# A recommender kernel's tail: ten dummy matmuls ahead of layer 2 removed, two small VectorE instructions exchanged

## The chip, the cores and the metric

The kernel runs on one core of a Trainium2 chip. The metric is the device time of one execution in microseconds (us). Engines are called by the names of the profile: PE (TensorE, matmuls), PEld (its weight loads), DVE (VectorE), ACT (ScalarE), POOL (GpSimd) and SP (the DMA queue of SyncE). L926 is line 926 of the kernel.

## The reference, cut to what matters

A batch of 1024 rows, 26 sparse fields and 13 dense values passes through an embedding lookup, two factorisation terms (fm1, fm2) and a two-layer network with BatchNorm over the batch after each layer:

```python
dnn = A.reshape(1024, 26 * 26 * 16)                    # gathered embeddings
dnn = dnn + relu(X_dense @ dense_W.T + dense_b)
h = relu(_bn(dnn @ W1.T + b1, g1, beta1))              # 256 features
h = relu(_bn(h @ W2.T + b2, g2, beta2))                # 128 features
out = h @ Wout.T + bout
return sigmoid(fm1 + fm2 + out)

def _bn(x, g, b):
    m, v = mean(x, axis=0), var(x, axis=0)
    return (x - m) * rsqrt(v + 1e-5) * g + b
```

## The kernel before, in words

Features lie on the partitions and the batch along the free dimension, so that BatchNorm's mean and variance are sums along a row. Layer 1 walks over K = 10816 in tiles of 128 rows and two halves of the batch (512 columns each); each unit turns gathered rows round on PE, adds the dense part, splits the values into a high and a low part and multiplies three terms into four PSUM banks, `acc[t][g]`: h tile t (128 of the 256 features) and batch half g. That takes the first 330 us or so and isn't touched.

The tail follows when `acc` is complete. There is no scheduler: each engine has its own program, written out in order, and waits on semaphores.

- **DVE** takes the statistics of `acc[0]` (L755), aggregates them (L759), and runs `normalise(0)`, which makes a scale (column 5 of the small tile `bn`) and a shift (column 6) for each feature. Then it does the same for h tile 1. `normalise` reads the square root of the variance that ACT has made meanwhile (L555), takes its reciprocal (L742), multiplies it by gamma (into column 1), forms the correction of one Newton step from the reciprocal (into column 3), and joins the two: (column 3 + 1.5) times column 1 (L746). `link(ins)` makes an instruction raise a semaphore, for which DVE then waits before its next instruction; an instruction without it is followed at once.
- **ACT** applies scale, shift and Relu to the banks (L569) and writes h1, in pieces: four of 256 columns for h tile 0; for h tile 1 two of 128 and two of 256 columns, and the last 256 columns are made by DVE (L771, L772). The second piece of 256 waits for DVE's piece.
- **PE** multiplies h1 by W2 (`layer2`, L926) into four PSUM tiles `l2ps[0]` to `l2ps[3]` of 256 columns each (quarters of the batch; in the profile `xps`): first h tile 0 for all quarters, as ACT's pieces arrive, then the eight small products of fm1's dense part (L935), then h tile 1 in the order piece 0, piece 1 (together quarter 0), DVE's quarter 3, quarter 1, quarter 2. Between L935 and the second h tile stand ten matmuls of `stay_warm` (L794, called at L937): they multiply parts of the identity matrix into the free bank `acc[0][1]`, and no instruction reads what they write. Another 18 of them stand behind layer 2 (L952), ahead of the last products (L959).
- **DVE** takes the statistics of each quarter when its product is complete (L775), aggregates (L777), runs `normalise(2)`, and writes its share of h2 (L783, L785); **ACT** writes the rest (L576). PE multiplies h2 by Wout (L959), ACT applies the Sigmoid (L579), and SP writes the result out (L378).

In the profile h1 and h2 appear as `kept`, a tile whose room they take over, and W2 as `w`.

Of the kernel before, what the change touches and what calls it, by code (L numbers as in the profile page):

```python
# [175 lines left out]
def recommender(nc, table, w1t, small, d1, xs, params, w2t, parts, out):  # L176
    f32, f32r, bf16, i32 = mybir.dt.float32, mybir.dt.float32r, mybir.dt.bfloat16, mybir.dt.int32
    ALU = mybir.AluOpType
# [4 lines left out]
    with ctx:  # L183
        def sb(name, shape, dt):
            return ctx.enter_context(nc.sbuf_tensor(name, shape, dt))

        def pb(name, shape, dt):
            return ctx.enter_context(nc.psum_tensor(name, shape, dt))
# [29 lines left out]
        bn = sb("bn", [P, 8, NHT + 1], f32)  # L218
# [18 lines left out]
        def combos(of_):  # L237

            at, _, n = parts_at[of_]
            return room(at, n * SPLIT_K // 2).bitcast(bf16).rearrange("p (n i j r) -> p n i j r", i=PARTS, j=PARTS, r=DR)  # L240
# [20 lines left out]
        acc = [[pb(f"acc{t}{g}", [P, HB], f32) for g in range(2)] for t in range(NHT)]  # L261
# [320 lines left out]
        def _(dve):  # L582
            steps = [0]

            def link(ins):

                steps[0] += 1
                ins.then_inc(step_done, 1)
                dve.wait_ge(step_done, steps[0])
# [140 lines left out]
            def normalise(t, bias, g, beta):  # L730


                c = slice(t, t + 1)
                raw_mean, var = mv[:, t, 0:1], mv[:, t, 1:2]
                bias, g, beta = (par[:, at:at + 1] for at in (bias, g, beta))
                nc.vector.tensor_scalar(bn[:, 4, c], var, EPS, -0.5, ALU.add, ALU.mult)

                link(nc.vector.tensor_tensor(bn[:, 0, c], raw_mean, bias, ALU.add))
                nc.vector.tensor_tensor(bn[:, 7, c], bias, bn[:, 0, c], ALU.subtract)
                dve.wait_ge(std_done, t + 1)  # L740

                link(nc.vector.reciprocal(bn[:, 2, c], bn[:, 1, c]))  # L742
                nc.vector.tensor_tensor(bn[:, 1, c], bn[:, 2, c], g, ALU.mult)
                link(nc.vector.scalar_tensor_tensor(out=bn[:, 3, c], in0=bn[:, 4, c], scalar=bn[:, 2, c], in1=bn[:, 2, c],
                                                    op0=ALU.mult, op1=ALU.mult))
                link(nc.vector.scalar_tensor_tensor(out=bn[:, 5, c], in0=bn[:, 3, c], scalar=1.5, in1=bn[:, 1, c],  # L746
                                                    op0=ALU.add, op1=ALU.mult))
                nc.vector.scalar_tensor_tensor(out=bn[:, 6, c], in0=bn[:, 7, c], scalar=bn[:, 5, c], in1=beta,
                                               op0=ALU.mult, op1=ALU.add).then_inc(norm_done, 1)
# [9 lines left out]
            nc.vector.bn_aggr(mv[:, 0, :], stats[:, 0, 0:2, :]).then_inc(aggr_done, 1)  # L759
            dve.wait_ge(aggr_done, 1)  # L760
            normalise(0, C_B1, C_G1, C_BETA1)
            statistics(1, 0)
            link(statistics(1, 1))
            nc.vector.bn_aggr(mv[:, 1, :], stats[:, 1, 0:2, :]).then_inc(aggr_done, 1)
            dve.wait_ge(aggr_done, 2)
            normalise(1, C_B1 + 1, C_G1 + 1, C_BETA1 + 1)

            dve.wait_ge(norm_done, 2)
# [8 lines left out]
            nc.vector.bn_aggr(mv[:, NHT, :], stats[:, NHT, :, :]).then_inc(aggr_done, 1)  # L777
            dve.wait_ge(aggr_done, NHT + 1)
            normalise(NHT, C_B2, C_G2, C_BETA2)
            dve.wait_ge(norm_done, NHT + 1)  # L780
            for i in range(QB // P):
# [6 lines left out]
        def _(pe):  # L788
            def stay_warm(n, spare):

                for _ in range(n):
                    nc.tensor.matmul(spare[:, 0:2 * P], ident16[:, 0:P], ident16[:, 0:2 * P], start=True, stop=True)  # L794
# [139 lines left out]
            for t in range(NBT):  # L934
                nc.tensor.matmul(logits[:, t:t + 1], xd[0:SPLIT_K, t * P:(t + 1) * P],  # L935
                                 dense[0:SPLIT_K, FM1_COL:FM1_COL + 1], start=(t == 0), stop=False, skip_group_check=True)
            stay_warm(10, acc[0][1])  # L937
            def layer2_act(i):

                pe.wait_ge(h1_done[1], i + 1)  # L940
                return layer2(1, *H1_ACT[1][i])
# [77 lines left out]
```

## Time and profile before

| | us |
|---|---|
| median of three runs | 347.47 |
| lowest and highest run | 347.15, 348.3 |
| the profiled execution | 347.17 |
| its span, from the first to the last instruction | 345.4 |
| mean granted clock of TensorE over the span | 0.997 of full |

The profile is of one execution; times in it count from the span's start, and the 1.8 us beside the span lie around the program. The timeline gives start and duration of instructions, with the idle time ahead and what ended it in brackets; neighbours of one kind are merged into one row with a count. The chain of waits follows the last instruction back to what released it, step by step, so that its pieces add up to the span. A matmul's end is modelled. One product of float32 data by `layer2` shows as two PE records, so that ten records of the second h tile are five products.

### The profile page before, as it was taken

The page shows a single profiled execution, that of the slowest core. Times are in us where ns is not written, and L with a number is a line of the kernel's source. Part 1 is how long each engine was busy: PE and PEld are TensorE (multiplying, and loading weights), DVE is VectorE, ACT ScalarE, POOL GpSimd, SP SyncE. Part 2 cuts the span into 40 slices and gives each one's busy share as a digit, 9 for nine tenths or more (in the row PEclk, how much of TensorE's full clock was granted, in tenths as well). Part 3 has the DMA queues.
Part 4 walks back from the last instruction along what each step waited for, and adds up shares of the span by engine and source line. Part 5 has one row for each costly group of instructions (what it writes and reads, how often), then busy time and mean ns, then how long its engine had stood idle before and what let it go on. Part 6 is the DMA issues. An engine that isn't in the chain of part 4 may idle for free.

```text
span 345.4 us, 7020 instructions
## 1 busy us (share of the span) xinstructions
PE 338.4 (98%) x2160; PEld 281.1 (81%) x2160; DVE 235.0 (68%) x885; ACT 265.6 (77%) x528; POOL 213.6 (62%) x245
## 2 busy tenths in 40 slices
PE   6999999999999999999999999999999999999996
PEld 4688888888888888888888888888888888888865
DVE  4656566766564566665567776787878798778584
ACT  6687888997879879787878868777777777767754
POOL 6777777777777777777656776377777747000100
PEclk9999999999999999999999999999999999999998
DMA  5776777888877777777746667556678958300000
GB/s 152 198 201 196 229 228 207 234 244 281 255 197 199 222 207 187 203 235 195 202 151 184 200 185 222 144 165 206 197 188 191 241 137 161 80 2 2 0 2 0
DMA packets 22411, 59.84 MB, mean 173 GB/s; under 512 B 4936, under 2 KB 5320, under 8 KB 22376
## 3 DMA queue, kind: packets, MB, share of 16 engines
q0 software_dynamic: 13312, 44.42, 48.2%
q1 hardware_dynamic: 8920, 14.98, 13.6%
q8 instruction: 17, 0.28, 0.3%
q14 instruction: 18, 0.15, 0.2%
q10 hardware_dynamic: 144, 0.01, 0.0%
HBM read 58.69 MB, written 0.70 MB: 172 GB/s over the span
## 4 chain that ended last, share of the span: by engine, by line
PE 95%; DVE 2%; DMA 1%; ACT 1%; issue 0%; SPq 0%
PE acc L863 67%; PE xps L817 13%; PE xps L839 12%; PE acc L880 1%; PE xps L926 1%; DMA kept<-small 1%; PE acc L959 1%; DVE stats L775 1%; PE xps L794 0%; DVE stats L755 0%; PE acc L794 0%; DVE xlo L695 0%; ACT xhi L524 0%; ACT kept L569 0%; DVE kept L607 0%
## 5 line engine op out<-in xcount | busy, mean ns | idle before, releaser
L415 POOL DMA_INDIRECT gath<-table,idx x208 | 203.9, 980 | 65.9 <-issue 56.9
L695 DVE TENSOR_TENSOR xlo<-xps,xhi 128x512 fp32r<-128x512 f32 x167 | 115.4, 691 | 96.5 <-ACT xhi L524 94.6
L863 PE MATMUL acc<-xhi,whi 128*128 128x512 f32 x334 | 145.3, 435 | 0.6 <-DVE xlo L695 0.6
L513 ACT ACTIVATE xps<-xps 128x512 f32<-128x512 f32 x170 | 99.4, 586 | 57.0 <-PE xps L817 55.7
L863 PE MATMUL acc<-xlo,whi 128*128 128x512 f32 x334 | 131.3, 393 | 0.0
L863 PE MATMUL acc<-xhi,wlo 128*128 128x512 f32 x334 | 131.2, 393 | 0.0
L524 ACT CAST xhi<-xps 128x512 fp32r<-128x512 f32 x167 | 99.0, 593 | 10.3 <-PE xps L839 10.0
L839 PEld LDWEIGHTS xps<-identr,gathr 128*128 128x128 f32 x624 | 81.8, 141 | 20.7 <-DMA gath<-table,idx 0.8
L817 PE MATMUL xps<-xd,dense 126*128 126x256 bf16 x340 | 90.5, 287 | 0.0
L839 PE MATMUL xps<-identr,gathr 128*128 128x128 f32 x624 | 83.1, 245 | 0.0
L863 PEld LDWEIGHTS acc<-xhi,wlo 128*128 128x128 f32 x334 | 62.7, 188 | 14.3
L863 PEld LDWEIGHTS acc<-xhi,whi 128*128 128x128 f32 x334 | 65.1, 195 | 8.5 <-issue 0.8
L863 PEld LDWEIGHTS acc<-xlo,whi 128*128 128x128 f32 x334 | 63.4, 190 | 7.2
L673 DVE CUSTOM_DVE_ANT_0 product<-gath,kept 128x16 f32<-128x16 f32 (+11 forms) x192 | 48.9, 262 | 0.0
L673 DVE CUSTOM_DVE_ANT_1 product<-gath,kept 128x208 f32<-128x208 f32 x104 | 38.3, 370 | 0.3
L407 POOL TENSOR_TENSOR fm<-fm,gath 128x8 f32<-128x8 f32 x25 | 7.1, 283 | 45.9 <-PE xps L839 39.5
L817 PEld LDWEIGHTS xps<-xd,dense 126*128 126x128 bf16 x340 | 33.2, 98 | 0.7 <-issue 0.5
L701 DVE TENSOR_TENSOR wlo<-wraw,whi 128x512 fp32r<-128x512 f32 x43 | 29.4, 684 | 1.3 <-ACT whi L434 1.3
L434 ACT CAST whi<-wraw 128x512 fp32r<-128x512 f32 x43 | 26.9, 625 | 0.0
L673 DVE DVE_READ_ACCUMULATOR2_ANT fm<- 128x1 f32 x296 | 24.2, 82 | 0.0
L449 ACT COPY kept<-gath 128x832 f32<-128x832 f32 x26 | 23.2, 894 | 0.0
L467 ACT COPY tails<-gath 128x128 f32<-128x128 f32 x48 | 14.8, 308 | 0.0
(82 smaller groups left out, 124.0 us busy)
## 6 DMA issues: line engine op xcount, KB each, us to landing
wraw<-w1t SPq DMA_DIRECT2D x43, 256.0 KB, 3.4
gath<-table,idx POOLq DMA_INDIRECT x208, 3.5
dense<-parts SPq DMA_DIRECT2D x24, 84.0 KB
parts<-dense SPq DMA_DIRECT2D x3, 227.7 KB, 3.6
dense<-d SPq DMA_DIRECT2D x1, 227.9 KB, 4.0
dense<-d SPq DMA_DIRECT2D x1, 227.5 KB, 4.1
kept<-small SPq DMA_DIRECT2D x1, 196.0 KB, 2.6
w<-w2t SPq DMA_DIRECT2D x1, 128.0 KB, 3.9
```

Source lines behind the costliest of these rows:

```text
L415: nc.gpsimd.indirect_dma_start(gath[:, f % NA, t, :], None, table, bass.IndirectOffsetOnAxis(ap=idx[:, f, t:t + 1], axis=0)).then_inc(gath ...
L434: nc.scalar.copy(whi[:, c % NW, :], wraw[:, c % NWRAW, :]).then_inc(whi_done, 1)
L449: last = nc.scalar.copy(kept[:, tiles, f, :, :], src[:, :, SQ:F, :])
L467: nc.scalar.copy(tails[:, tiles, f % NTAIL, :], src).then_inc(tails_done, 1)
L513: nc.scalar.activation(xps[u % NPS][:], xps[u % NPS][:], ACT.Relu).then_inc(relu_done, 1)
L524: nc.scalar.copy(x_at(xhi, late_hi, u), xps[u % NPS][:]).then_inc(hi_done, 1)
L673: nc.vector.tensor_tensor_reduce(product[:, n % 2, 0:width].rearrange("p (j d) -> p j d", d=D_EMB), a[:, at:at + width].rearrange("p (j d) ...
L695: nc.vector.tensor_tensor(x_at(xlo, late_lo, u), xps[u % NPS][:], x_at(xhi, late_hi, u).bitcast(f32), ALU.subtract).then_inc(lo_done, 1)
L701: nc.vector.tensor_tensor(wlo[:, c % NW, :], wraw[:, c % NWRAW, :], whi[:, c % NW, :].bitcast(f32), ALU.subtract).then_inc(wlo_done, 1)
L817: ins = nc.tensor.matmul(xps[j % NPS][:, cols], dense[0:SPLIT_K, kt * P:(kt + 1) * P], xd[0:SPLIT_K, at:at + n], start=(half == 0), stop=( ...
L839: ins = nc.tensor.matmul(xps[j % NPS][:, q * P:(q + 1) * P].bitcast(f32r), rows, identr[:], start=False, stop=(q == HALF - 1), is_transpos ...
L863: ins = nc.tensor.matmul(acc[t][g][:], weights, moving, start=(kt == 0 and term == 0), stop=(kt == NKT - 1 and term == 2))
```

## The change

The call `stay_warm(10, acc[0][1])` ahead of layer 2 of the second h tile is removed. In `normalise`, which is called three times, the product with gamma and the Newton correction are issued in the opposite order; the second of the two, for which DVE waits, is now the product.

```diff
                 link(nc.vector.reciprocal(bn[:, 2, c], bn[:, 1, c]))
-                nc.vector.tensor_tensor(bn[:, 1, c], bn[:, 2, c], g, ALU.mult)
-                link(nc.vector.scalar_tensor_tensor(out=bn[:, 3, c], in0=bn[:, 4, c], scalar=bn[:, 2, c], in1=bn[:, 2, c],
-                                                    op0=ALU.mult, op1=ALU.mult))
+                nc.vector.scalar_tensor_tensor(out=bn[:, 3, c], in0=bn[:, 4, c], scalar=bn[:, 2, c], in1=bn[:, 2, c],
+                                               op0=ALU.mult, op1=ALU.mult)
+                link(nc.vector.tensor_tensor(bn[:, 1, c], bn[:, 2, c], g, ALU.mult))
                 link(nc.vector.scalar_tensor_tensor(out=bn[:, 5, c], in0=bn[:, 3, c], scalar=1.5, in1=bn[:, 1, c],
                                                     op0=ALU.add, op1=ALU.mult))
...
             for t in range(NBT):
                 nc.tensor.matmul(logits[:, t:t + 1], xd[0:SPLIT_K, t * P:(t + 1) * P],
                                  dense[0:SPLIT_K, FM1_COL:FM1_COL + 1], start=(t == 0), stop=False, skip_group_check=True)
-            stay_warm(10, acc[0][1])
             def layer2_act(i):
```

On PE, in the tail, the program's order stands as follows (the two rows of 128x128 and 128x256 behind the removed one are the second h tile):

```order
 L926 MATMUL xps<-kept,w 128x256 x4
 L935 MATMUL acc<-dense,xd 128x1 x8
-L794 MATMUL acc<-ident 128x256 x10
 L926 MATMUL xps<-kept,w 128x128 x2
 L926 MATMUL xps<-kept,w 128x256 x3
```

The second h tile's products now stand directly behind the eight small ones. On DVE, in each of the three calls of `normalise`:

```order
 L739 TENSOR_TENSOR bn<-par,bn 128x1
 L742 RECIPROCAL bn<-bn 128x1
-L743 TENSOR_TENSOR bn<-bn,par 128x1
-L744 SCALAR_TENSOR_TENSOR bn<-bn 128x1
+L743 SCALAR_TENSOR_TENSOR bn<-bn 128x1
+L745 TENSOR_TENSOR bn<-bn,par 128x1
 L746 SCALAR_TENSOR_TENSOR bn<-bn 128x1
 L748 SCALAR_TENSOR_TENSOR bn<-bn,par 128x1
```

The Newton correction has moved ahead of gamma's product, and L746 now waits for the product. ACT, POOL and SP have the same instructions in the same order.

## Rows read from the trace of the kernel before

**Rows 1.** Chain of waits from 334.72: start us, us, what

```profile
334.72 0.70 PE xps L926 x2
335.42 0.18 PE acc L935 x8
335.60 1.11 PE acc L794 x10
336.72 0.46 PE xps L926 x4
...
337.20 0.43 DVE stats L775
...
338.07 0.87 DVE stats L775 x2
```

**Rows 2.** Timeline, ACT and DVE, pieces of the second h tile

```profile
335.22 0.46 ACT L569 ACTIVATE kept<-acc,bn 128x128 f32<-128x128 f32 x1 [0.55 <-DVE bn L748]
...
335.58 0.45 ACT L569 ACTIVATE kept<-acc,bn 128x128 f32<-128x128 f32 x1
...
335.80 0.29 DVE L772 TENSOR_SCALAR kept<-kept 128x256 f32<-128x256 f32 x1
...
335.92 0.56 ACT L569 ACTIVATE kept<-acc,bn 128x256 f32<-128x256 f32 x1
...
336.37 0.57 ACT L569 ACTIVATE kept<-acc,bn 128x256 f32<-128x256 f32 x1
```

**Rows 3.** Timeline, PE, layer 2 of the second tile; each product has two records

```profile
336.55 0.28 PE L926 MATMUL xps<-kept,w 128*128 128x128 f32 x1
...
336.55 0.61 PE L926 MATMUL xps<-kept,w 128*128 128x128 f32 x4
...
337.00 0.81 PE L926 MATMUL xps<-kept,w 128*128 128x256 f32 x3
...
338.08 0.38 PE L926 MATMUL xps<-kept,w 128*128 128x256 f32 x1
```

**Rows 4.** Timeline, ACT and PE, two products of the first tile that waited

```profile
332.47 0.56 ACT L569 ACTIVATE kept<-acc,bn 128x256 f32<-128x256 f32 x1 [1.00 <-DVE bn L748]
...
333.18 0.67 PE L926 MATMUL xps<-kept,w 128*128 128x256 f32 x2 [0.47 <-ACT kept L569]
...
334.12 0.55 ACT L569 ACTIVATE kept<-acc,bn 128x256 f32<-128x256 f32 x1
```

**Rows 5.** Timeline, PE, behind layer 2

```profile
338.44 2.13 PE L794 MATMUL acc<-ident 128*128 128x256 bf16 x18
341.29 2.01 PE L959 MATMUL acc<-par,kept 128*128 128x1 f32 x16 [0.72 <-DVE kept L785]
```

**Rows 6.** Windows: us, busy PE, PEld, DVE, ACT, POOL, granted clock, DMA, GB/s

```profile
340.00:341.00 1.00, 0.56 (x6) 0.26 (x3) 0.87 (x4) 0.99 (x3) 0.00 (x0) 1.00 0.00 0
...
343.60:343.80 0.20, 0.00 (x0) 0.00 (x0) 0.00 (x0) 0.00 (x0) 0.00 (x0) 0.52 0.00 0
```

**Rows 7.** Timeline, DVE, unwaited and waited pairs in the normalisations

```profile
332.22 0.22 DVE L748 SCALAR_TENSOR_TENSOR bn<-bn,par 128x1 f32<-128x1 f32 x1
332.36 0.69 DVE L755 BATCH_NORM_STATS2 stats<-acc 128x6 f32<-128x512 f32 x1
...
339.33 0.15 DVE L738 TENSOR_TENSOR bn<-mv,par 128x1 f32<-128x1 f32 x1
...
339.52 0.16 DVE L739 TENSOR_TENSOR bn<-par,bn 128x1 f32<-128x1 f32 x1
...
339.79 0.16 DVE L743 TENSOR_TENSOR bn<-bn,par 128x1 f32<-128x1 f32 x1
339.87 0.21 DVE L744 SCALAR_TENSOR_TENSOR bn<-bn 128x1 f32<-128x1 f32 x1
340.11 0.16 DVE L746 SCALAR_TENSOR_TENSOR bn<-bn 128x1 f32<-128x1 f32 x1
```

**Rows 8.** Line 794, warm-ups of the start: ns least, median, most; first and last start

```profile
L794 PE MATMUL xps<-ident x24: 272/421/421, 1.9 to 11.2; 128*128 128x256 bf16 x24
```

## The prediction, written before the changed kernel ran

> **What bounds the kernel now.** I read the page first: TensorE (PE) is busy for nearly all of the span, and in layer 1 the chain of waits hardly leaves it. The change, however, touches only the last 16 us, so what it is worth is read from the chain there, not from the share of busy time. [Rows 1] give that chain from the first h tile's last layer-2 product onward. Its pieces are, in order: the first h tile's last layer-2 product, 8 small products of the logits, 1.11 us of the ten warm-up matmuls, four records of layer 2 and the four BatchNorm statistics on VectorE (DVE). The reader is to see that the warm-ups stand on the chain with nothing beside them.
>
> Why they stand there is seen by setting ScalarE (ACT) against PE. ACT delivers the second h tile in four pieces. They end at 335.22 + 0.46 = 335.68, 335.58 + 0.45 = 336.03, 335.92 + 0.56 = 336.48 and 336.37 + 0.57 = 336.94; DVE delivers the fifth at 335.80 + 0.29 = 336.09 [rows 2]. PE takes the first of them only at 336.55 [rows 3], 0.87 us after it was there, because its queue is served in order and the tenth warm-up stands ahead of it. The statistics start at 337.20, as soon as the products of the first two pieces are done, and then follow one another without a gap: the first takes 0.43, and the last two run from 338.07, two times 0.43 later, for 0.87 [rows 1].
>
> **Removing the ten warm-ups.** They were 1.11 us of the chain, but not all of it comes back: with them gone PE is free at 335.60 (335.42 + 0.18, [rows 1]) and waits for ACT instead. The new wait ends with the second piece, at 336.03, since the first statistic needs both halves of its bank. What is left to price is the way from the end of that piece to the end of its product, when PE has been waiting. The trace shows two such starts, both 256 columns wide [rows 4]: ACT ended at 332.47 + 0.56 = 333.03 and the product at 333.18 + 0.67 = 333.85, which is 0.82 us; and ACT ended at 334.12 + 0.55 = 334.67 and the product at 334.72 + 0.70 = 335.42 [rows 1], which is 0.75. Here the product is 128 columns wide, and its last record takes 0.28 instead of 0.38 [rows 3], so 0.10 comes off: 0.72 or 0.65. The lower bound is a product that runs as the pieces do in a full queue: four 128-wide records took 0.61 [rows 3], so records stand (0.61 - 0.28) / 3 = 0.11 apart and two take 0.39; with the 0.15 from ACT's end to PE's start at 333.18 that is 0.54. I take **0.65**, the row nearest in place, since it is the last product ahead of the place, with PE waiting in the same way. The first statistic then starts at 336.03 + 0.65 + 0.02 (the hand-over now, from 336.72 + 0.46 = 337.18 to 337.20, [rows 1]) = 336.70 instead of 337.20: **0.50 us earlier**; by the ends, 0.61 or 0.43.
>
> Is anything late next? The other three statistics need one product each. A 256-wide record takes 0.38, and three of them take 0.81 [rows 3], so records stand (0.81 - 0.38) / 2 = 0.22 apart and a product adds 0.43, exactly what a statistic takes. The three start now at 337.00, 337.43 and 337.86; 0.50 earlier that is 336.50, 336.93 and 337.36. Their pieces are there at 336.09, 336.48 and 336.94 [rows 2], with 0.15 for the hand-over at 336.24, 336.63 and 337.09. So none of them waits for its piece, the four statistics keep their row, and all that hangs on them moves by the same 0.50: the aggregate, the normalisation, the Sigmoid's table load, h2, the last products. The 18 later warm-ups move along as well; in the trace they end at 338.44 + 2.13 = 340.57 and PE then idles for 0.72 before the last products [rows 5], and both edges shift together. Nothing reads what the ten wrote. No DMA, no ACT instruction and no POOL instruction moves.
>
> **The clock.** The ten matmuls had no reader; what they may have held up is TensorE's clock. The rows show the granted clock at 1.00 (2.4 GHz) through the whole tail, also where PE was busy for only 0.56 of a microsecond (340 to 341), and it drops to 0.50 (1.2 GHz) only after the last product, which ends at 341.29 + 2.01 = 343.30 [rows 5]: from 343.6 to 343.8 its mean is 0.52 [rows 6]. Without the ten, PE would rest from 335.60 to about 335.73 and again briefly between the first two products, in sum less than the 0.44 us that were idle in 340 to 341. By these rows the clock stays up and the term is nothing. The Trainium skill, page "TensorE: Matmul & The Clock Gate", section on the clock gate, says that "the default state is throttled, and activity releases the throttle"; by that rule less PE work speaks against this edit, and it is the first rival below.
>
> **gamma's product behind the Newton step.** Each of three normalisations issues the same two DVE instructions in the other order; the one that the next instruction waits for is now the plain product and not the longer one. Before, the product started at 339.79, the Newton term 0.08 later and the next instruction at 340.11: 0.32 us [rows 7]. After, the term starts first; then comes the product, after an interval x, and a waited-for product costs 0.19 until the next instruction (339.33 to 339.52, [rows 7]). x is not in the trace for just this pair. The plain product lets the next start 0.08 behind it, as just seen; the only unwaited successor of one that takes a scalar per partition from memory, like the Newton term, starts 0.14 behind it (332.22 to 332.36, [rows 7]); if nothing overlapped, x would be the term's 0.21. So a normalisation costs 0.08 + 0.19 = 0.27, 0.33 or 0.40 in place of 0.32: from 0.05 less to 0.08 more. I take 0.14, the like kind, so 0.01 more each. All three stand on DVE's chain, so 0.03 more in sum (ends: 0.15 less, 0.24 more).
>
> **Sum.** 0.50 - 0.03 = 0.47 us off. The profiled execution took 347.17 us, with 345.4 of span; less 0.47 that is 346.70. It was 0.30 below the median of the runs shown, 347.47 (347.15 to 348.3), so for a median I forecast 347.47 - 0.47 = **347.0 us**, 0.14% less. A measurement of this kernel can tell about 0.3%, 1.04 us, from no change, so the forecast counts as within.
>
> **Rivals.**
> 1. *The clock falls ahead of the second tile's products (slower).* Place: the stretch from 335.6 to 336.7, where the ten stood; it decides if the granted clock is at 0.50 by the time the products run, that is from about 335.8 on. Price: the ten records of layer 2 stand 0.11 apart (four) and 0.22 apart (six) [rows 3], 1.76 us, and at half the clock once more as much; the 18 warm-ups stand ahead of the last products and take 2.13 [rows 5], of which all but the last one's own time (0.27, the least of a warm-up's in [rows 8]) doubles, 1.86 more. They would end at 340.57 - 0.50 + 1.76 + 1.86 = 343.69, and the last products, now at 341.29, would start there: 2.4 later. If these stay slow as well, another 2.0 at most. Time: 349.9 to 351.9. For it: in the first stretch of the kernel a 256-wide warm-up took 421 ns in the median and 272 at the least [rows 8]; that the lower clock was the reason there is an estimate of mine, no clock row of this kernel shows it. Against it: the clock rows above. If the fall came only behind layer 2, at the 18 warm-ups, it would be 1.86 - 0.72 - 0.50 = 0.6 slower, and more with slow last products. Chance 0.10.
> 2. *Restarts eat the gain.* Each product finds PE waiting and pays a fresh start, since ACT's pieces come 0.35 to 0.46 apart and a product takes nearly as long. At 334.72 the product took 0.70 where a queued one takes 0.38 + 0.22 = 0.60, so 0.10 for each of the three later products: 0.47 - 0.30 = 0.17 off, 347.3. Against it: PE is behind ACT from the third product on, by the times above. Chance 0.12.
> 3. *Both edits at their good end.* 0.61 + 0.15 = 0.76 off: 346.7. For it: the short hand-overs in a full queue; against it: the row at 334.72 and the 0.14 behind an instruction of the Newton term's kind. Chance 0.16.
>
> **How the numbers follow.** The forecast has 0.62, the rivals 0.10, 0.12 and 0.16. The three cases without a clock fall lie between 346.7 and 347.3, all within 0.3% of 347.47. The range reaches below to the case that all 1.11 us of the chain and 0.15 of the normalisations come back, 347.47 - 1.26 = 346.2, and above to the highest run shown less the forecast gain, 348.3 - 0.47 = 347.8, and 0.1 more since the case of rival 2 has its runs higher: 346.2 to 347.9. Rival 1 lies outside, and about 0.08 for runs that scatter further. Faster by over 0.3% needs 1.04 us, which only scatter on top of rival 3 can give: 0.08. Slower by over 0.3% is rival 1 with a little scatter: 0.11. Within: 0.81.
>
> **What would show it.** In the profile after: no warm-ups between the logits' products and the second tile's; PE's first record of that tile waiting for ACT and starting some 0.05 to 0.15 behind the end of ACT's first piece; the first of the four statistics 0.43 to 0.61 nearer to the release of the second h tile than the 337.20 - 335.22 = 1.98 of now, so about 1.48; the four statistics without gaps; 0.32 to 0.33 from the Newton term's start to the next instruction; granted clock 1.00 until the last product. Gaps between the statistics would be rival 2, a start 1.4 or less behind the release together with 0.27 in the normalisations rival 3. A clock row at 0.50 ahead of the last products, or 256-wide records of layer 2 standing 0.4 apart, would prove the forecast wrong, and so would a statistic that starts as late as before.

## The result and the profile after

| | median, us | lowest to highest | runs |
|---|---|---|---|
| before | 347.29 | 346.92 to 348.49 | 20 |
| changed | 346.75 | 346.09 to 347.63 | 20 |

The ratio is 0.9981, 95% interval 0.9974 to 0.9987: 0.66 us off, 0.45 to 0.90 (the medians are 0.54 apart). That is less than the 0.3% from which the prediction counts a change, and clear of zero. The profiled execution of the changed kernel was one of the long ones, 347.63 us with a span of 345.8: its first statistic of layer 1 starts at 330.56, where that of before starts at 329.49. Nothing that the change touches comes ahead of that point, and over all profiled kernels below it lies anywhere from 329.26 to 330.56. So the two traces are compared from there on, and within the tail from the *release*, the start of ACT's first piece of the second h tile.

The two ends of the tail in the kernel before, from its timeline:

```profile
329.49 1.41 DVE L755 BATCH_NORM_STATS2 stats<-acc 128x6 f32<-128x512 f32 x2
...
343.34 0.18 ACT L579 ACTIVATE fin<-acc 128x8 f32<-128x8 f32 x1 [0.90 <-PE acc L959]
```

and the timeline of the changed kernel, the same two ends and what answers to [rows 2 to 5]:

```profile
330.56 1.40 DVE L755 BATCH_NORM_STATS2 stats<-acc 128x6 f32<-128x512 f32 x2
...
336.27 0.46 ACT L569 ACTIVATE kept<-acc,bn 128x128 f32<-128x128 f32 x1 [0.55 <-DVE bn L748]
...
336.31 0.34 PE L935 MATMUL acc<-dense,xd 126*128 126x1 bf16 x8
...
336.63 0.45 ACT L569 ACTIVATE kept<-acc,bn 128x128 f32<-128x128 f32 x1
...
336.78 0.49 PE L926 MATMUL xps<-kept,w 128*128 128x128 f32 x2
...
337.13 0.19 PEld L926 LDWEIGHTS xps<-kept,w 128*128 128x128 f32 x1
...
337.66 1.73 DVE L775 BATCH_NORM_STATS2 stats<-xps 128x6 f32<-128x256 f32 x4 [0.51 <-PE xps L926]
...
338.89 2.13 PE L794 MATMUL acc<-ident 128*128 128x256 bf16 x18
...
341.75 2.01 PE L958 MATMUL acc<-par,kept 128*128 128x1 f32 x16 [0.73 <-DVE kept L785]
...
343.79 0.18 ACT L579 ACTIVATE fin<-acc 128x8 f32<-128x8 f32 x1 [0.90 <-PE acc L958]
```

From the first statistic of layer 1 to the end of the Sigmoid it was 343.52 - 329.49 = 14.03 us and is 343.97 - 330.56 = 13.41: 0.62 less. From the release to the first statistic of layer 2 it was 1.98 [rows 1, 2] and is 337.66 - 336.27 = 1.39: 0.59 less, which is the change nearly whole. PE now idles from the logits' products until ACT's first piece is there at 336.73 and starts at 336.78. The second piece ends at 337.08, and the load for its product starts at 337.13: the wait that took the place of the ten is the one that the prediction named. The four statistics run without a gap, 1.73 for the four, and the 18 warm-ups still end 0.73 ahead of the last products.

The chain of waits of the changed kernel, from the release on; the warm-ups are no longer on it [rows 1]:

```profile
336.27 0.47 ACT kept L569
336.74 0.04 issue
336.78 0.85 PE xps L926 x4
337.63 0.02 issue
337.66 0.43 DVE stats L775
```

The normalisation, DVE's timeline of the changed kernel:

```profile
332.76 0.22 DVE L743 SCALAR_TENSOR_TENSOR bn<-bn 128x1 f32<-128x1 f32 x1
332.89 0.15 DVE L745 TENSOR_TENSOR bn<-bn,par 128x1 f32<-128x1 f32 x1
333.08 0.16 DVE L746 SCALAR_TENSOR_TENSOR bn<-bn 128x1 f32<-128x1 f32 x1
```

gamma's product starts 0.13 behind the Newton term, and L746 0.19 behind the product: 0.32 us, as in the old order [rows 7]. In all three normalisations it is 0.32. The exchange is worth 0.00 here.

The windows of the changed kernel (us, busy PE, PEld, DVE, ACT, POOL, granted clock, DMA share, GB/s):

```profile
336.00:337.00 1.00, 0.87 (x12) 0.64 (x11) 0.91 (x3) 0.73 (x3) 0.00 (x0) 1.00 0.00 0
...
343.50:344.00 0.50, 0.26 (x3) 0.17 (x2) 0.00 (x0) 0.18 (x1) 0.00 (x0) 1.00 0.00 0
```

The granted clock is 1.00 where the ten stood and until the last product is done.

### The profile page after: what moved, and what is told of

It reads as the page before. It is cut to its first block, busy times and chain, and to the rows that moved or that the text cites. A ratio compares the mean times of both kernels' runs of the same rounds, so it can differ in the third digit from the quotient of the medians.

```text
span 345.8 us, 7000 instructions
## 1 busy us (share of the span) xinstructions
PE 338.0 (98%) x2150; PEld 281.2 (81%) x2150; DVE 235.1 (68%) x885; ACT 265.5 (77%) x528; POOL 213.4 (62%) x245
## 4 chain that ended last, share of the span: by engine, by line
PE 79%; POOL 11%; issue 4%; DVE 3%; DMA 2%; ACT 0%; POOLq 0%; DVEq 0%
PE acc L863 57%; POOL gath L415 11%; PE xps L839 10%; PE xps L817 10%; DMA gath<-table,idx 1%; DVE stats L755 1%; DMA kept<-xs 1%; PE acc L958 1%; DVE stats L775 1%; PE xps L926 0%; DVE bn L748 0%; DVE bn L743 0%; DVE bn L746 0%; DVE bn L739 0%; ACT kept L569 0%
```

## The experiments

Theory A: layer 2's second tile used to wait for the ten warm-ups and now waits for ACT's second piece; that is the whole gain, and the exchange on DVE is worth nothing. Rival B: part of the gain is the exchange. Rival C: each warm-up costs its own time. After these, D to G ask about the clock. The kernels ran in three sets, each with runs of the kernel before of its own; a ratio is to these.

| kernel | ratio (95% interval) | release to first statistic, us | last products, us |
|---|---|---|---|
| only the ten gone | 0.9994 (0.9985 to 1.0003) | 1.38 | 2.01 |
| only the exchange | 0.9996 (0.9987 to 1.0005) | 1.98 | 2.11 |
| five warm-ups | 0.9985 (0.9976 to 0.9994) | 1.43 | 2.41 |
| twenty warm-ups | 1.0038 (1.0025 to 1.0052) | 3.07 | 2.01 |
| the change again | 0.9971 (0.9961 to 0.9981) | 1.38 | 2.01 |
| only the ten gone, again | 0.9977 (0.9967 to 0.9987) | 1.39 | 2.01 |
| the change without the 18 | 1.0001 (0.9992 to 1.0010) | 1.38 | 3.57 |
| the change, one piece for the first quarter | 0.9973 (0.9963 to 0.9982) | 1.36 | 2.01 |
| before without the 18 | 1.0019 (1.0006 to 1.0032) | 1.98 | 3.58 |
| the change with 24 for the 18 | 0.9981 (0.9973 to 0.9990) | 1.38 | 2.01 |

The first four rows are one set, the next four the second, the last two the third. The two columns on the right are differences of timeline rows like those above.

**Each part alone.** The kernel before without the ten, and the kernel before with the exchange alone:

```diff
-            stay_warm(10, acc[0][1])
```

> Compared by the release (start of ACT's first piece of the second h tile) to the first statistic of layer 2: 1.98 us before, 1.39 after the change. Theory A (PE now waits for ACT's second piece, and that is the whole gain; the exchange on DVE is worth nothing): 1.39 here, time 0.6 us below before, ratio 0.998. Rival B (part of the gain is the exchange on DVE, 0.05 in each of three normalisations): 1.39 too, but only 0.45 us below before, ratio 0.9987, and 0.32 from L743 to L746 stays.

> Theory A: the first statistic 1.98 us behind the release as before, 0.32 us from the first of the two exchanged instructions to L746 as before, time as before (ratio 1.000). Rival B: a shorter 0.27 per normalisation somewhere, 0.15 us off in sum, ratio 0.9996.

In the trace both do what theory A says. Without the ten, the release is at 335.63 and the first statistic at 337.01; with the exchange alone the first statistic stays 1.98 behind the release, and the 0.32 of each normalisation is as it was. (Its last products took 2.11 instead of 2.01, as in this execution the clock fell within them: the granted clock was 0.55 from 343.4 to 343.6.) Its time is not told apart from that of before, but 0.9996 is also the ratio that rival B expected, so here too the rows decide and not the time. The time of the first kernel missed, however: 0.9994 where 0.998 was expected, with a tail as short as the changed kernel's. So it ran again in a set with the changed kernel:

> The changed kernel once more, beside the one below, since that one's time came out higher in the first set (ratio 0.9994) though its tail in the profile was as short (1.39 us from the release to the first statistic, 13.41 from the first statistic of layer 1 to the Sigmoid's end). Theory A: ratio 0.998 again, and no difference between the two of them beyond the interval. Rival B: this one 0.15 us or more faster than the one below.

> Only the ten warm-ups removed, the old order on DVE, once more. Theory A: ratio 0.998, like the changed kernel of the same set; 1.39 us from the release to the first statistic. Rival B: 0.15 us or more above the changed kernel.

This time the two came out at 0.9971 and 0.9977 with intervals that overlap, and rival B's 0.15 us (0.0004) lies within them: time alone can't exclude an exchange of that size; the rows, with 0.32 in both orders, do. Why the kernel without the ten stood at 0.9994 in the first set is open. Its profiled execution shows 13.41 us from the first statistic of layer 1 on, no more than the changed kernel. A hint stands in the mean clock of the runs: 4 of its 11 had 0.996 or less and took 347.17 to 347.46 us, against 3 of the changed kernel's 29. But 347.44 came with a clock of 1.000 too, so an early fall of the clock is at most a part of it, and no profile of those runs shows it.

**Half the warm-ups, and twice.**

```diff
-            stay_warm(10, acc[0][1])
+            stay_warm(5, acc[0][1])
```

and `stay_warm(20, ...)` in its place, both with the exchange on DVE.

> Five warm-ups instead of ten or none. Theory A: the first warm-up starts 0.24 us behind the release, five take 5 x 0.109, so layer 2 starts at 0.79 and its four records end at 0.79 + 0.34 + 0.28 = 1.40: first statistic at 1.42 behind the release against 1.39 with none, since five hide behind ACT's pieces; time within 0.05 us of the change. Rival C (each warm-up costs its time): half the way back, 1.68 behind the release, 0.3 us slower than the change.

> Twenty warm-ups. Theory A and rival C alike: all ten more lie on the path, first statistic at 0.24 + 20 x 0.109 + 0.34 + 0.28 + 0.02 = 3.06 us behind the release (1.98 with ten), time 1.1 us above before, ratio 1.003. A theory by which the warm-ups are hidden anyway: as before.

PE's timeline with five, the release being at 336.20:

```profile
336.44 0.71 PE L794 MATMUL acc<-ident 128*128 128x256 bf16 x5
336.98 1.91 PE L926 MATMUL xps<-kept,w 128*128 128x128 f32 x10
...
337.63 1.73 DVE L775 BATCH_NORM_STATS2 stats<-xps 128x6 f32<-128x256 f32 x4 [0.56 <-PE xps L926]
...
341.72 2.41 PE L959 MATMUL acc<-par,kept 128*128 128x1 f32 x16 [0.73 <-DVE kept L785]
```

The first statistic stands 1.43 behind the release, 0.04 more than with none, and not the 1.68 of rival C. Twenty put it at 338.31 - 335.24 = 3.07, 1.09 behind ten; the ratio of 1.0038 holds the expected 1.003 within its interval. So the cost has a corner: while ACT makes its first two pieces, five warm-ups cost 0.04 in all; five more cost 1.98 - 1.43 = 0.55, and the ten after that 0.109 each. That decides against rival C, and it shows that ten were about five too many. The ratio with five, 0.9985, is 0.0004 above the 0.9981 of the changed kernel. In its profiled execution, of 348.04 us, the last products took 2.41 instead of 2.01. The clock fell within them, as the windows of that kernel show (columns as above):

```profile
342.00:343.00 1.00, 1.00 (x10) 1.00 (x10) 0.23 (x1) 0.87 (x2) 0.00 (x0) 1.00 0.00 0
343.00:343.20 0.20, 0.20 (x4) 0.20 (x3) 0.00 (x0) 0.00 (x0) 0.00 (x0) 0.92 0.00 0
343.20:344.20 1.00, 0.94 (x5) 0.85 (x4) 0.00 (x0) 0.03 (x1) 0.00 (x0) 0.50 0.00 0
```

**ACT's pieces.** If ACT's work on the first quarter sets the start, one piece of 256 columns should serve as well as two of 128:

```diff
-        H1_ACT = (..., [(0, P), (P, QB), (QB, 2 * QB), (2 * QB, 3 * QB)])
+        H1_ACT = (..., [(0, QB), (QB, 2 * QB), (2 * QB, 3 * QB)])
...
-            layer2_act(0)
-            layer2_act(1).then_inc(l2_done, 1)
+            layer2_act(0).then_inc(l2_done, 1)
...
-            for i in (2, 3):
+            for i in (1, 2):
```

> ACT makes the first quarter of the second h tile in one piece of 256 columns instead of two of 128. By theory A the first statistic waits for the end of ACT's work on that quarter and one product: 0.56 + 0.75 + 0.02 = 1.33 us behind the release instead of 1.39 (0.81 + 0.55 + 0.02), since a 256-wide product that waited took 0.75; the later pieces are 0.25 earlier. Time 0.05 us below the changed kernel, not to be told apart by time. A rival by which PE's work and not ACT's pieces sets the start: as late or later, 1.39 or more.

```profile
335.12 0.56 ACT L569 ACTIVATE kept<-acc,bn 128x256 f32<-128x256 f32 x1 [0.56 <-DVE bn L748]
...
335.74 0.70 PE L926 MATMUL xps<-kept,w 128*128 128x256 f32 x2 [0.24 <-ACT kept L569]
...
336.48 1.73 DVE L775 BATCH_NORM_STATS2 stats<-xps 128x6 f32<-128x256 f32 x4 [0.48 <-PE xps L926]
```

ACT and DVE's statistic in this kernel's timeline: 336.48 - 335.12 = 1.36, earlier than 1.39 as theory A says, by 0.03 instead of 0.06: ACT's end to the product's end took 335.74 + 0.70 - 335.68 = 0.76, and the hand-over to DVE 0.04. The step is small beside the 1.38 to 1.39 in which the traces of the kernels without the ten agree, and goes the way of theory A. In time it can't be told from the changed kernel (0.9973 and 0.9971 in one set).

**What the later warm-ups hold.** Since the ten held nothing that the rows show, the 18 were taken out as well, first from the changed kernel, then from the kernel before, which keeps its ten:

```diff
-            stay_warm(18, acc[0][1])
```

> The 18 later warm-ups gone as well. PE then idles from the end of layer 2 to the last products, about 2.9 us instead of 0.73. Theory D (the clock stands at full through such gaps as the rows show): last products 2.01 us as before, time as the changed kernel. Rival E (the clock falls when PE has nothing to do): the granted clock is at 0.50 when the last products run, they take 2.4 to 4.0 us, time 0.4 to 2.0 us above the changed kernel.

> The kernel before with its ten warm-ups ahead of layer 2, but without the 18 behind it. Theory F (the ten hold no clock that the last products need; only what PE does right ahead of them counts): the clock falls as it did without both, granted 0.50 by the last products, which take 3.4 to 3.6 us instead of 2.01, ratio to before 1.003 to 1.005; first statistic 1.98 us behind the release. Rival G (the ten carry the clock over the gap): last products 2.01, time as before.

The changed kernel without the 18, PE's timeline, and its windows (columns as above):

```profile
338.10 0.29 PE L950 MATMUL acc<-fin,ident 128*128 128x8 f32 x2
341.10 3.57 PE L957 MATMUL acc<-par,kept 128*128 128x1 f32 x16 [2.71 <-DVE kept L785]
```

```profile
338.00:341.00 3.00, 0.39 (x4) 0.27 (x2) 2.72 (x14) 1.90 (x4) 0.00 (x0) 1.00 0.00 0
341.00:341.50 0.50, 0.40 (x2) 0.41 (x3) 0.47 (x3) 0.50 (x2) 0.00 (x0) 0.55 0.00 0
341.50:344.60 3.10, 3.10 (x15) 3.08 (x15) 0.12 (x1) 0.74 (x2) 0.00 (x0) 0.50 0.00 0
```

PE had nothing to do for 2.71 us; the granted clock was 1.00 up to 341.0, fell right behind that, and was 0.50 while the last products ran, and these took 3.57 instead of 2.01. The kernel was 0.0030 above the changed kernel of its set, about 1.0 us. Theory D is out, E holds. With the ten in place and the 18 gone it is the same, 3.58 us in the profiled execution:

```profile
336.32 1.91 PE L926 MATMUL xps<-kept,w 128*128 128x128 f32 x10
338.07 0.28 PE L951 MATMUL acc<-fin,ident 128*128 128x8 f32 x2
341.05 3.58 PE L958 MATMUL acc<-par,kept 128*128 128x1 f32 x16 [2.70 <-DVE kept L785]
```

So F holds against G: the ten don't carry the clock to the last products. The ratio of 1.0019 is below the expected 1.003 to 1.005, though: of the 12 runs nine took 348.4 to 349.0 us and three 346.8 to 347.2. In those three the mean clock of the span was 0.997 or 0.998, in the nine 0.991 to 0.995. So the clock does not fall at the same place of the program in every execution. Where the 18 stay, the ten change little in this: a mean clock of 0.996 or less stands beside 10 of the 78 runs of the kernel before in the three sets, and beside 9 of the 59 runs of those without the ten (the change twice, only the ten gone twice, one piece).

The other way round, with 24 for the 18:

> The changed kernel with 24 instead of 18 warm-ups behind layer 2. Six more take 6 x 0.109 = 0.65 us, less than the 0.73 that PE idles there now. Theory F: the last products start at the same time (11.19 us behind the first statistic of layer 1) and take 2.01, with idle time of 0.08 ahead of them; time as the changed kernel or, where the clock would have fallen within the last products, up to 0.4 less. A rival by which more PE work ahead delays them: start 0.1 or more later.

```profile
338.40 2.78 PE L794 MATMUL acc<-ident 128*128 128x256 bf16 x24
341.25 2.01 PE L958 MATMUL acc<-par,kept 128*128 128x1 f32 x16
```

The six more fill the idle time: the 24 end at 338.40 + 2.78 = 341.18, the last products start 0.07 behind and take 2.01, at the same distance from layer 1's first statistic as in the changed kernel (341.25 - 330.06 = 11.19, and 341.75 - 330.56). The ratio is 0.9981, that of the change. No version here beats the changed kernel by more than its interval.

## Why the prediction was right, and the step that missed

*What bounds.* Right: the ten stood on the chain alone, and what ended the new wait is ACT's second piece. The five and the twenty warm-ups show the corner between the two waits.

*Removing the ten.* The mechanism was right, and the size was off: the term was 0.50 with ends of 0.61 and 0.43, and it is 0.59. The step that failed is "its last record takes 0.28 instead of 0.38, so 0.10 comes off: 0.72 or 0.65". The width counts twice. In the row that was taken, 256 columns wide, PE started 0.05 behind ACT's end; the first record took 0.48 and the second started behind it by 0.70 - 0.38 = 0.32. At 128 columns PE again started 0.05 behind ACT's end (337.08 to 337.13), but the second record ends 0.49 behind the first one's start, so it starts 0.49 - 0.28 = 0.21 behind. That is another 0.11 off: the hand-over to DVE came at 337.63, 0.55 behind ACT's end and not 0.65. The lower bound of 0.54 came close by luck: its start, 0.15 behind ACT's end, was 0.10 too late, and its records, 0.11 apart, 0.10 too close.

The rows for the step, before and after, PE's timeline:

```profile
334.72 0.48 PE L926 MATMUL xps<-kept,w 128*128 128x256 f32 x1
```

```profile
337.13 0.38 PE L926 MATMUL xps<-kept,w 128*128 128x128 f32 x1
...
337.13 0.49 PE L926 MATMUL xps<-kept,w 128*128 128x128 f32 x2
```

*Is anything late next.* Right: 1.73 for four statistics without a gap. Rival 2, restarts that eat the gain, is out by that row.

*The exchange.* The forecast was 0.01 more for each normalisation, by x = 0.14 and 0.19; the rows show 0.13 and 0.19, so 0.00. The choice of the like row was right, and the ends (0.05 less, 0.08 more) are out, and with them the second half of rival 3. The first half of rival 3, a gain of 0.61 with a start 1.4 or less behind the release, is close to what happened: 0.59 and 1.39.

*The clock.* Rival 1 did not happen: the clock stayed at 1.00 where the ten stood. The throttle that it rests on is real in this tail: behind 2.7 us of idle PE the last products ran at 0.50 and took 1.56 longer. The Trainium skill, page "TensorE: Matmul & The Clock Gate", section on the clock gate, says that activity releases the throttle; the trace agrees for the 18 (1.00 with them, 0.50 without); without the ten, the clock stayed at 1.00. What the second tile's products would take at the lower clock was not seen in any run. The estimate beside rival 1, that the lower clock made the first warm-ups of the kernel slow, stays open: in the trace of before twelve of them took 2.74 us from 1.89 on, 0.21 apart, and four from 10.91 on 0.60, 0.11 apart, but the windows from 0 to 11.5 us show a granted clock of 1.00 at both.

*The sum.* 0.47 was forecast, 347.0 us. By the trace it is 0.62 (0.59 and 0.00, the rest rounding and hand-overs), by the runs 0.66 in one set and 1.0 (0.66 to 1.36) in the other. Of the 0.25 between 347.0 and the measured 346.75, 0.18 is the median of three runs that the forecast started from, 347.47 against 347.29 over 20 runs. That the time lies in 346.2 to 347.9 says little for the mechanism, as the times of rivals 2 and 3 lie there too; the rows tell them apart. The bound of 0.3% was too wide for this kernel with 20 runs: the interval is 0.13% wide.

## What to carry to other kernels

Before removing filler from a queue, look for what the engine would wait for next: of the 1.11 us of the ten, only the 336.72 - 336.03 = 0.69 by which they outlasted ACT's second piece could come back, and some 0.1 of that went into the product that now finds PE waiting (0.55 in place of the 0.46 of four queued records); 0.59 was left. Filler cost next to nothing where the engine idled anyway, and its full time from the moment at which the input of the work behind it was ready: count it to that corner, and judge each group of it by the wait that it stands in. Here the ten cost 0.59 us, while the 18 saved 0.7 to 1.0 (ratios 0.0019 and 0.0030). When a duration is taken from a row of another size, scale every record of the group, not only the last.

## What was not expected of the hardware

The clock's fall in the last microseconds moves from execution to execution: in the profile of before it came at about 343.6, 0.3 behind the last product, in the kernel with five warm-ups within the last products (2.41 us instead of 2.01), and in the changed kernel at about 345.4, 1.6 behind the last product. In the kernel before without the 18 the runs form two groups that lie 1.2 us apart or more, and their mean clocks differ as well. A difference of a few tenths of a microsecond between two kernels of this kind needs the rows of the tail beside the time.
